# Gated cross-attention block: softmax sums by pairs of heads, with an adding DMA from GpSimd

### Which function is being tuned?

```python
# x: 2 x 1024 x 512, context: 2 x 2048 x 512, 16 heads of 64
q = (layernorm(x) @ Wq) by heads
k, v = split(layernorm(context) @ Wkv) by heads; k = rope(k)
attn = softmax(clip(q @ k.T * 64**-0.5, -11, 11))      # rows over 2048 context positions
x = x + tanh(g_xattn) * ((attn @ v) @ Wo + bo)
y = layernorm(x)                                       # then an int8-quantised product
x = x + tanh(g_ffn) * (quantised(y) @ quantised(rhs)) * scales
```

### Which lines change?

The two j parts of a half's sums are added together by a DMA that GpSimd issues with an adding write, from SBUF to SBUF, 0.5 MB each. TensorE then sums both halves of a pair with one group of four matmuls, behind the third batch of the next pair. Copy, store, load, reciprocal, broadcast and the multiplication come once a pair. `prob_sum` and `o_raw` have a slot for each of two successive pairs. The last pair's sums are done in the output stage, in the second bank of `ffn_ps`. VectorE waits at the start of attention until all of V is stored.

```diff
+    def sums(self, pe, n, slot, bank):
         late = self.late
+        for half in range(2):
+            pe.wait_ge(late.folded[half], 16 * (n + 1))
+        if not isinstance(n, int) or n >= 1:
+            pe.wait_ge(late.sum_copied, n)
+        for a in range(2):
+            for half in range(2):
+                row = (2 * a + half) * SUM_ROWS
+                last = pe.matmul(bank[row:row + SUM_ROWS, :], self.ones[:, 0:SUM_ROWS],
+                                 late.prob_sum[:, slot, half, 0, a, :], start=True, stop=True)
+        last.then_inc(late.summed, 1)
...
+        def ending(n, where):
+            ends.store_sums(sp, n)
+            ends.load_sums(sp, n)
+            ends.store_reciprocals(sp, n)
+            ends.load_reciprocals(sp, n)
+            ends.store_output(sp, n, *where)
...
+                ending(n - 1, last)
+                load(n + 2, slot, *ahead)
...
+    @block.gpsimd
+    def _(pool):
+        def fold(n, slot, half):
+            halves = late.prob_sum[:, slot, half, :, :, :]
+            pool.wait_ge(added, ADDS * (2 * n + half + 1))
+            pool.dma_start(halves[:, 0, :, :], halves[:, 1, :, :], accum_op=ALU.add).then_inc(late.folded[half], 16)
+
+        for n in range(ALLPAIRS):
+            for half in range(2):
+                fold(n, n % 2, half)
...
-        def sums(n, half):
-
-            pe.wait_ge(added, ADDS * (2 * n + half + 1))
-            if not (first(n) and half == 0):
-                pe.wait_ge(late.sum_copied, 2 * n + half)
-            for j in range(2):
-                for a in range(2):
-                    row = (2 * j + a) * SUM_ROWS
-                    last = pe.matmul(sum_ps[row:row + SUM_ROWS, :], ones[:, 0:SUM_ROWS], prob_sum[:, half, j, a, :],
-                                     start=True, stop=True)
-            last.then_inc(summed, 1)
...
-                if b == 1 and not first(n):
-                    sums(n - 1, 1)
-                if b == HALF_BATCHES + 1:
-                    sums(n, 0)
+                if b == 2 and not first(n):
+                    ends.sums(pe, n - 1, 1 - slot, sum_ps[:, :])
...
-                if b == 2 and not first(n):
-                    copy_sums(n - 1, 1)
-                if b == HALF_BATCHES + 2:
-                    copy_sums(n, 0)
+                if b == 3 and not first(n):
+                    ends.copy_sums(act, n - 1, sum_ps[:, :])
...
-                add_probs(n, b)
-                if b == 7 and not (isinstance(n, int) and n == ALLPAIRS - 1):
-                    ends.reciprocals(dve, n, 0)
-                if b == 1 and not first(n):
-                    ends.normalise(dve, n - 1, 0)
-                if b == 3 and not first(n):
-                    ends.reciprocals(dve, n - 1, 1)
-                if b == 5 and not first(n):
-                    ends.normalise(dve, n - 1, 1)
-
+                add_probs(n, slot, b)
+                if b == 4 and not first(n):
+                    ends.reciprocals(dve, n - 1)
+                if b == 6 and not first(n):
+                    ends.normalise(dve, n - 1, 1 - slot)
+
+        for s in range(CT):
+            dve.wait_ge(v_stored[s], 16 * CCH)
         all_pairs(dve, pair)
...
+            if isinstance(t, int) and t == 1:
+                ends.sums(pe, LAST, 1, ffn_ps[:, 1, :])
```

More of the change, by code:

```diff
@@ L62, in flamingo_kernel @@
     v_scr = nc.dram_tensor("v_scr", (BATCH * NS, INNER), F32, kind="Internal").ap()
-    sum_scr = nc.dram_tensor("sum_scr", (ALLPAIRS, 2, 4, CH), F32, kind="Internal").ap()
-    rec_scr = nc.dram_tensor("rec_scr", (ALLPAIRS, 2, 2, CH), F32, kind="Internal").ap()
+    sum_scr = nc.dram_tensor("sum_scr", (ALLPAIRS, 4, CH), F32, kind="Internal").ap()
+    rec_scr = nc.dram_tensor("rec_scr", (ALLPAIRS, 2, NQ), F32, kind="Internal").ap()
     stat_scr = nc.dram_tensor("stat_scr", (2 * CCH, CH), F32, kind="Internal").ap()
@@ L120, in flamingo_kernel @@
         late = Late(sb, sem, o_raw, o_out)
-        ends = PairEnds(late, sum_scr, rec_scr, o_scr)
+        ends = PairEnds(late, sum_scr, rec_scr, o_scr, ones)
         with ExitStack() as stage:
             attention(nc, stage, load_pair, k_st, q_st, v_st, kqv_in, v_stored, late, ends, gate_tanh, bo, ready,
-                      bo_row, o_scr, ones)
+                      bo_row, o_scr)
         with ExitStack() as stage:
@@ L145, in __init__ @@
         self.bo_gated = sb("bo_gated", [P, DIM])
-        self.o_raw = o_raw
+        self.o_raw = [o_raw, sb("o_raw1", [P, NQ])]
         self.o_out = o_out
         self.recip = sb("recip", [P, NQ])
+        self.prob_sum = sb("prob_sum", [P, 2, 2, 2, 2, CH])
         self.sum_row = sb("sum_row", [P, CH])
-        self.sum_sq = sb("sum_sq", [P, 2, 4, CH // P])
-        self.sum_both = sb("sum_both", [P, 2, 2, CH // P])
-        self.rec_sq = sb("rec_sq", [P, 2, 2, CH // P])
+        self.sum_sq = sb("sum_sq", [P, 4, CH // P])
+        self.rec_sq = sb("rec_sq", [P, 4, CH // P])
         self.o_loaded = [sem(f"o_loaded{i}") for i in range(2)]
@@ L155, in __init__ @@
         self.prepared_in = sem("prepared_in")
+        self.folded = [sem(f"folded{i}") for i in range(2)]
+        self.summed = sem("summed")
         self.sum_copied = sem("sum_copied")
         self.sum_stored = sem("sum_stored")
-        self.sum_in = [sem(f"sum_in{i}") for i in range(2)]
-        self.sum_joined = sem("sum_joined")
+        self.sum_in = sem("sum_in")
         self.rec_made = sem("rec_made")
-        self.rec_stored = [sem(f"rec_stored{i}") for i in range(2)]
-        self.rec_in = [sem(f"rec_in{i}") for i in range(2)]
+        self.rec_stored = sem("rec_stored")
@@ L163, in __init__ @@
+        self.rec_in = sem("rec_in")
         self.o_copied = sem("o_copied")
         self.o_made = sem("o_made")
-        self.o_stored = [sem(f"o_stored{i}") for i in range(2)]
+        self.o_stored = sem("o_stored")
 class PairEnds:
-    def __init__(self, late, sum_scr, rec_scr, o_scr):
-        self.late, self.sum_scr, self.rec_scr, self.o_scr = late, sum_scr, rec_scr, o_scr
-    def store_sums(self, sp, n, half):
+    def __init__(self, late, sum_scr, rec_scr, o_scr, ones):
+        self.late, self.sum_scr, self.rec_scr, self.o_scr, self.ones = late, sum_scr, rec_scr, o_scr, ones
@@ L173, in store_sums @@
+    def sums(self, pe, n, slot, bank):
         late = self.late
-        sp.wait_ge(late.sum_copied, 2 * n + half + 1)
-        sp.dma_start(self.sum_scr[n, half], late.sum_row[0:P:SUM_ROWS, :]).then_inc(late.sum_stored, 16)
-    def load_sums(self, sp, n, half):
-        late = self.late
-        sp.wait_ge(late.sum_stored, 16 * (2 * n + half + 1))
-        sp.dma_start(late.sum_sq[:, half, :, :], self.sum_scr[n, half].rearrange("g (p j) -> p g j", p=P)
-                     ).then_inc(late.sum_in[half], 16)
@@ L183, in store_reciprocals @@
-    def store_reciprocals(self, sp, n, half):
+        for half in range(2):
[7 more added lines that the diff above has]
+                                 late.prob_sum[:, slot, half, 0, a, :], start=True, stop=True)
@@ L184, in store_reciprocals, with copy_sums, store_sums @@
+        last.then_inc(late.summed, 1)
+    def copy_sums(self, act, n, bank):
+        late = self.late
+        act.wait_ge(late.summed, n + 1)
+        if not isinstance(n, int) or n >= 1:
+            act.wait_ge(late.sum_stored, 16 * n)
+        act.activation(late.sum_row[:, :], bank, ACT.Copy).then_inc(late.sum_copied, 1)
+    def store_sums(self, sp, n):
         late = self.late
-        sp.wait_ge(late.rec_made, 2 * n + half + 1)
-        sp.dma_start(self.rec_scr[n, half].rearrange("a (p j) -> p a j", p=P), late.rec_sq[:, half, :, :]
-                     ).then_inc(late.rec_stored[half], 16)
@@ L189, in load_reciprocals, with load_sums @@
-    def load_reciprocals(self, sp, n, half):
+        sp.wait_ge(late.sum_copied, n + 1)
+        sp.dma_start(self.sum_scr[n], late.sum_row[0:P:SUM_ROWS, :]).then_inc(late.sum_stored, 16)
+    def load_sums(self, sp, n):
         late = self.late
-        sp.wait_ge(late.rec_stored[half], 16 * (n + 1))
+        sp.wait_ge(late.sum_stored, 16 * (n + 1))
+        sp.dma_start(late.sum_sq[:, :, :], self.sum_scr[n].rearrange("g (p j) -> p g j", p=P)
+                     ).then_inc(late.sum_in, 16)
@@ L192, in load_reciprocals, with store_reciprocals @@
+    def store_reciprocals(self, sp, n):
+        late = self.late
+        sp.wait_ge(late.rec_made, n + 1)
+        sp.dma_start(self.rec_scr[n].rearrange("a (h p j) -> p (a h) j", h=2, p=P), late.rec_sq[:, :, :]
+                     ).then_inc(late.rec_stored, 16)
+    def load_reciprocals(self, sp, n):
+        late = self.late
+        sp.wait_ge(late.rec_stored, 16 * (n + 1))
         for a in range(2):
-            sp.dma_start(late.recip[a * DHEAD:(a + 1) * DHEAD, half * CH:(half + 1) * CH],
-                         self.rec_scr[n, half, a:a + 1, :].broadcast_to((DHEAD, CH))).then_inc(late.rec_in[half], 16)
@@ L196, in store_output @@
```

(121 more changed lines are left out.)

### Where does the old version spend its time?

The page is one execution under the profiler, slowest core; times in us unless marked ns, Lnnn a source line. Parts: engine busy times, 40 slices in busy tenths (PEclk is TensorE's granted clock), DMA queues, the critical chain, the costliest instruction groups (busy, mean ns, idle before and its releaser), DMA issues. The chain is left out here.

```text
span 1454.1 us, 22438 instructions
## 1 busy us (share of the span) xinstructions
PE 1436.6 (99%) x7934; PEld 867.3 (60%) x7934; DVE 1266.0 (87%) x1114; ACT 702.9 (48%) x819; POOL 102.0 (7%) x66
## 2 busy tenths in 40 slices
PE   9999999999999999999999999999999999999997
PEld 8888888888886444444444444444444444444774
DVE  7767877887856999999999999999999999997987
ACT  4432222222224566566566566566566566554342
POOL 1400000000000000000000000000000000002774
PEclk9999999999999999999999999999999999999998
DMA  8997877776687157352353352352353352303552
GB/s 278 333 263 257 271 241 249 243 251 216 224 240 229 25 131 213 94 132 66 95 131 69 91 131 67 93 131 63 97 131 68 92 131 65 96 16 95 166 161 87
DMA packets 156991, 219.22 MB, mean 151 GB/s; under 512 B 39696, under 2 KB 89872, under 8 KB 149776
## 3 DMA queue, kind: packets, MB, share of 16 engines
q1 hardware_dynamic: 152816, 212.55, 50.1%
q10 hardware_dynamic: 4128, 6.04, 1.2%
HBM read 133.70 MB, written 84.84 MB: 150 GB/s over the span
## 5 line engine op out<-in xcount | busy, mean ns | idle before, releaser
L1232 ACT ACTIVATE prob<-score_ps 128x1024 f32<-128x1024 f32 x512 | 482.9, 1032 | 198.2 <-PE score_ps L1179 198.2
L1191 PE MATMUL value_ps<-prob,v_st 128*64 128x512 f32 x2048 | 467.7, 598 | 1.2 <-DVE prob L1274 1.2
L1290 DVE TENSOR_TENSOR prob_sum<-prob_sum,prob 128x2048 f32<-128x2048 f32 x192 | 440.1, 2292 | 13.5
L1179 PE MATMUL score_ps<-q_st,k_st 64*128 64x512 f32 x3072 | 394.1, 402 | 2.1 <-PEq L112 2.1
L1179 PEld LDWEIGHTS score_ps<-q_st,k_st 64*128 64x128 f32 x3072 | 270.8, 184 | 173.5 <-issue 105.6
L1274 DVE TENSOR_SCALAR prob<-prob 128x4096 f32<-128x4096 f32 x128 | 292.7, 2287 | 41.0 <-ACT prob L1232 38.9
L1191 PEld LDWEIGHTS value_ps<-prob,v_st 128*64 128x64 f32 x2048 | 135.6, 136 | 267.9 <-issue 265.4
L1599 POOL MEMSET unround<- 128x1 f32 x1 | 0.1, 98 | 1267.1 <-POOLq L122 1267.1
L924 DVE TENSOR_TENSOR k_cos<-k_raw,rope 128x1024 f32<-128x1024 f32 x32 | 39.2, 1224 | 55.5 <-ACT k_raw L727 55.5
L727 ACT ACTIVATE k_raw<-proj_ps 128x1024 f32<-128x1024 f32 x31 | 31.9, 1028 | 106.6 <-PE proj_ps L245 106.1
L736 ACT ACTIVATE v_out<-proj_ps 128x1024 f32<-128x1024 f32 x31 | 31.9, 1028 | 104.3 <-PE proj_ps L245 104.3
(11 more groups left out here) (137 smaller groups left out, 1306.8 us busy)
## 6 DMA issues: line engine op xcount, KB each, us to landing
k_st<-k_scr SPq DMA_DIRECT2D x128, 256.0 KB, 6.3
k_scr<-k_hi SPq DMA_DIRECT2D x64, 256.0 KB, 2.9
v_scr<-v_out SPq DMA_DIRECT2D x32, 512.0 KB, 3.7
k_scr<-k_lo SPq DMA_DIRECT2D x64, 256.0 KB, 4.4
q_st<-q_scr SPq DMA_DIRECT2D x16, 1024.0 KB, 10.6
v_st<-v_scr SPq DMA_DIRECT2D x16, 1024.0 KB, 13.5
q_scr<-q_hi SPq DMA_DIRECT2D x32, 256.0 KB, 5.0
q_scr<-q_lo SPq DMA_DIRECT2D x32, 256.0 KB, 5.6
```

The source lines that it names most:

```text
L1179: last = pe.matmul(score_ps[:, u % BANKS, a, :], k_st[slot][rows, k_part, s * P:(s + 1) * P], q_st[slot][rows, q_part, cols], start=(t == ...
L1191: last = pe.matmul(value_ps[rows, :], v_st[slot][:, s, rows], prob[:, b % 2, i, a * CH:(a + 1) * CH], start=(s == 0), stop=(s == STEPS - 1))
L1232: act.activation(prob[:, b % 2, u % BATCH_UNITS, :], score_ps[:, u % BANKS, :, :], ACT.Exp, scale=SCALE).then_inc(exped, 1)
L1290: dve.tensor_tensor(total, total, halves[j], ALU.add).then_inc(added, 1)
```

### What were the times without the change?

| | before |
|---|---|
| median of 3 runs | 1459.88 us (1458.6 to 1459.95) |
| profiled execution's own time | 1455.88 us |
| its span | 1454.1 us |
| TensorE busy | 1436.6 us (99%) |
| VectorE busy | 1266.0 us (87%) |
| ScalarE busy | 702.9 us (48%) |
| GpSimd busy | 102.0 us (7%) |

### Faster or slower?

The edit cost 0.51% of the run time.

The changed kernel took 1467.39 us (median of 7 runs, 1462.74 to 1472.57), the kernel before 1459.88 us (median of 7 runs beside it). The ratio is 1.0051 with a 95% interval of 1.0034 to 1.0068: about 7.5 us slower. The profiled execution took 1462.74 us, its span is 1460.9 us (before 1454.1), and the mean granted clock is 0.991 (before 0.997). Of the runs of the experiments, two took 3652.86 us (load after the adding DMA) and 2895.64 us (last multiplication late): the medians count them, the ratios leave them out.

The account below looks back on a forecast made before the run. TensorE was taken to set the pace in attention, busy all 740.00 us. Fewer sum matmuls save 17.1 us, less 2 us for the last group and VectorE's wait: 15 us. Forecast 1445 us, range 1441 to 1463 us.

Parts of the forecast that it names:

- One group of sum matmuls a pair goes: Attention, TensorE: one group of four sum matmuls a pair in place of two saves 1.07 us a pair, 17.1 over 16.
- VectorE keeps up: Attention: VectorE, busy 51.9 us a pair against TensorE's 53.5, loses its joining adds; the margin shrinks but stays.
- The adding DMA lands in 5 to 10 us: Second half's fold beside the next 4 MB load: 0.5 MB takes 5 to 10 us; TensorE asks some 12 us later.
- The prediction's rival: Fold lands 3 us after TensorE asks; fifteen stalls, 45 us less 15 saved, about 1490 us; slower by over 0.2%: 0.18.
- I took off 2 us for the last group of sums and the close: Deduction of 2 us for the last group's cost in the output stage and VectorE's possible wait for stored V.
- VectorE's new wait for the stored V: Start of attention: the wait may hold up VectorE's first clip; covered within the 2 us deduction.

Follow-up runs that it names:

- load after the adding DMA: The changed kernel with each load of pair n+2 held until the second half's adding DMA of pair n has landed; median 1459.86 us.
- last multiplication late: The changed kernel with VectorE, in the last pair only, multiplying pair 14's output by its reciprocals behind the last batch; median 1467.10 us.

### Why was the prediction wrong?

I predicted 1445 us and the kernel took 1467.4 us, 7.5 us slower than before. The main cause is the adding DMA: with all 32 left out (and with them half of each sum), the other changes kept, the kernel took 1446.7 us. Three waits hang on it: TensorE's before the sums of nearly every pair, VectorE's in pair 1, and the one at the close of attention. With all three taken away and 31 of the 32 adding DMAs kept it took 1446.6 us.

- One group of sum matmuls a pair goes: 1.07 us a pair, 17 us in all, about 15 after deductions. Right. With the three waits gone the spacing of the pairs went from 54.5 to 53.6 us, attention became 15.6 us shorter in the trace (first scores to first output matmul, 879.4 to 863.9 us), and the kernels without the waits came out 12 to 14 us under the kernel before. (The 27 halves counted in 740 us give 54.8 us a pair; the timeline has the 54.5 that was used.)
- VectorE keeps up. Right for the steady pairs: with the three waits gone it was busy 706 of 740 us and TensorE all 740. Not for the last pair, where TensorE waited 2.05 us for the last clip (0.74 before).
- The adding DMA lands in 5 to 10 us, and TensorE asks some 12 us later, so it is just inside. This is the step that failed, as the landing was put too short and the wait behind it at nothing. The DMA takes 5.7 us alone but 12.6 us beside the 4 MB load of the pair after next, which is issued within half a microsecond of it. TensorE was ready 12.3 us after the issue: it stood idle 0.3 to 1.1 us before 11 of 14 groups of sums, near half of what each pair should have gained. With the load held back until the DMA had landed, every one from 840 to 1240 us landed in 5.7 to 5.8 us and the kernel took 1459.9 us, 7.5 us less. The prediction's rival had this mechanism and set it at 3 us a pair, for 1490 us; it was about 0.4 us a pair. By my estimate (1446.6 plus 7.5) this wait alone would have left the kernel some 5 us faster than before; it took the other two to make it slower.
- The Trainium skill, DMA: Bandwidth & Descriptors, section "Queues, rings and completion order", says that each DMA engine goes round robin between its queues, a packet at a time. The trace agrees: from 854 to 856 us, with both active, GpSimd's queue had 57 packets and SyncE's 51. The same page, section "Anatomy of one DMA", fits a DMA from GpSimd as 2.0 us plus its bytes over 436 GB/s, by which 512 KB would take 3.2 us, my estimate from that page; the trace has 5.7 us for this adding one with nothing beside it, and that decides.
- I took off 2 us for the last group of sums and the close. That covers the last group only: with the three waits gone the output stage was 2.0 us longer than before (118.2 to 120.1 us). The close was priced far too low. The output stage opened 6.1 us after GpSimd issued its last adding DMA, and TensorE, idle for 5.84 us, then ran its first eight matmuls at the half clock of 1.2 GHz (granted clock 0.50), 3.75 us for 2.08. With that one DMA left out the close was 7.8 us shorter in the trace and the kernel took 1462.5 us, 4.9 us less, in runs that spread over 11 us. By the Trainium skill, TensorE: Matmul & The Clock Gate, Part 1, the array is at half rate by default and activity releases it; these rows agree.
- VectorE's new wait for the stored V may hold up the first clip. It cost nothing: VectorE's idle time before its first clip was 10.97 us against 10.87.
- What the prediction did not look at is SyncE's order in pair 1. The sums of pair 0 stood behind a 4 MB load and the output weights, were stored 11.7 us after ScalarE had copied them, and VectorE, which meets the reciprocal in its program order, held the clip behind it: 7.49 us of wait, 3.23 us on TensorE, and half clock after it (granted clock 0.50 for the first 3.3 us). With those weights loaded one step earlier the kernel took 1459.5 us, 7.9 us less. The stall leans on the DMA too: without the adding DMAs and with the old order, VectorE waited 3.10 us and TensorE at most 0.6. How the DMA lengthens it no run separates; in the changed kernel's trace the sums' store and load are issued 9.6 us apart, without the adding DMAs 6.9.
- Moving the multiplication that stands ahead of the last clip behind it gave nothing (1467.1 us), as the close was held by GpSimd's DMA and not by TensorE.

### What carries over to other kernels?

A DMA that takes over an engine's work needs its landing time beside the traffic of that very moment, not alone: here 12.6 us for 5.7, and the consumer was ready after 12.3. When an in-order engine receives small results through DRAM, look at what the issuing engine has queued ahead of them in every iteration that is written out ahead of the loop, not only in the steady loop. A DMA issued from GpSimd as the last act of a stage holds up the next one (here it opened 6.1 us after the issue), and the clock lost meanwhile comes on top.

### What did the runs show of the hardware?

- An adding DMA of 512 KB from SBUF to SBUF occupied GpSimd for 2.03 us and landed 5.7 us after its start, beside VectorE at work; beside a 4 MB load on SyncE's queue it took 11.8 to 13.3 us in the steady pairs, and up to 15.0 us in pair 1 of two kernels.
- The load suffered little from it: its last piece took 14.4 us to land in place of 13.4.
- TensorE's granted clock fell to half after idle stretches of 2.05, 3.23 and 5.84 us in the changed kernel, but not after ones of 2.05 to 2.07 us at the same place in five of the variants. After the 2.10 us of idle time ahead of attention, which all eight kernels have, the first 48 score matmuls took 6.7 us in five traces and 7.6 to 7.8 us in three. What decides between these is not settled here.
- The changed kernel's seven runs spread over 10 us where the four with the three waits gone spread over 4. Two traces with the old order in pair 1 differ in what pairs 1 and 2 took, 114.6 and 119.7 us from the first group of sums to the third; why the runs differ is not shown.
